# Expert mixture: each half of the first two layers and each bank of the third is handed over by its own count

## The edit

PE waits before each half of the first two layers for that half's bank, and counts each half done. ACT waits for each half and counts each half it has written. In the third layer PE waits before each bank and counts each bank done, and DVE does the same with its adds, two tiles for each bank. In the last unit, which has one bank, that bank counts twice. Waits that need a whole layer (the cut on DVE, the weight loads on SP) now ask for two counts per expert. No computing instruction is added, taken away or moved in its engine's order.

```diff
 # SP
-                                sp.wait_ge(s_l, u * E + k + 1)
+                                sp.wait_ge(s_l, HALVES * (u * E + k + 1))
                                 load_weight(j, k + 2)
...
 # DVE, cut_layer
-                    dve.wait_ge((s_h1, s_h2)[j], m + 1)
+                    dve.wait_ge((s_h1, s_h2)[j], (m + 1) * HALVES)
...
 # DVE, gather_expert
-                    dve.wait_ge(s_l3, n_acc)
                     for i in range(size):
+                        if i % PAIR == 0:
+                            dve.wait_ge(s_l3, n_acc * 2 + (i // PAIR - 1))
                         last = nc.vector.scalar_tensor_tensor(x[:, s, i, :], bank3[i // 2][:, i % 2 * D:(i % 2 + 1) * D], gate[:, s, i, e:e + 1], x[:, s, i, :],
                                                               ALU.mult, ALU.add)
-                    last.then_inc(s_acc, 1)
-                    dve.wait_ge(s_acc, n_acc + 1)
+                        if i % PAIR == PAIR - 1:
+                            last.then_inc(s_acc, QUAD // size)
+                    dve.wait_ge(s_acc, n_acc * 2 + 2)
...
 # ACT, layer
-                    act.wait_ge((s_l1, s_l2)[j], m)
                     for a in range(HALVES):
                         q = e * HALVES + a
-                        last = nc.scalar.activation((h1, h2)[j][:, e % 2, a, 0:size * P], (bank1, bank2)[j][a][:, 0:size * P], ACT.Relu,
-                                                    bias=shift[:, j, q:q + 1], scale=gain[:, j, q:q + 1])
-                    last.then_inc((s_h1, s_h2)[j], 1)
+                        act.wait_ge((s_l1, s_l2)[j], m * HALVES + (a - 1))
+                        nc.scalar.activation((h1, h2)[j][:, e % 2, a, 0:size * P], (bank1, bank2)[j][a][:, 0:size * P], ACT.Relu,
+                                             bias=shift[:, j, q:q + 1], scale=gain[:, j, q:q + 1]).then_inc((s_h1, s_h2)[j], 1)
...
 # PE, wide (first and second layer)
                     for a in range(HALVES):
                         cols = slice(a * P, (a + 1) * P)
-                        last = product(bank[a][:, 0:size * P], lambda k: [w[j][:, e % 2, i, k, cols] for i in range(2)],
-                                       lambda k: [v[:, k, 0:size * P] for v in data])
-                    return last
+                        pe.wait_ge((s_h1, s_h2)[j], (m + e) * HALVES + (a + 1))
+                        product(bank[a][:, 0:size * P], lambda k: [w[j][:, e % 2, i, k, cols] for i in range(2)],
+                                lambda k: [v[:, k, 0:size * P] for v in data]).then_inc((s_l1, s_l2)[j], 1)
...
 # PE, third layer
                             pe.wait_ge(s_cut2, m + (e - 1))
-                            pe.wait_ge(s_acc, m + (e - 1))
                             for i in range(size):
+                                if i % PAIR == 0:
+                                    pe.wait_ge(s_acc, (m + (e - 2)) * 2 + (i // PAIR + 1))
...
-                            last.then_inc(s_l3, 1)
+                                if i % PAIR == PAIR - 1:
+                                    last.then_inc(s_l3, QUAD // size)
```

More of the change, by code:

```diff
@@ L3374, in _ @@
                 dve.wait_ge(s_w, 16 * len(loads))
-                dve.sem_inc(s_acc, 1)
+                dve.sem_inc(s_acc, 2)
                 cut_rows(1, QUAD)
@@ L3451, in _ @@
                 act.wait_ge(s_scale, 1)
-                act.sem_inc(s_h1, 1)
-                act.sem_inc(s_h2, 1)
+                act.sem_inc(s_h1, HALVES)
+                act.sem_inc(s_h2, HALVES)
                 all_units(act, unit)
@@ L3476, in product, with wide @@
                     return last
-                def wide(bank, j, e, data, size):
+                def wide(bank, j, m, e, data, size):
                     for a in range(HALVES):
                         cols = slice(a * P, (a + 1) * P)
-                        last = product(bank[a][:, 0:size * P], lambda k: [w[j][:, e % 2, i, k, cols] for i in range(2)],
-                                       lambda k: [v[:, k, 0:size * P] for v in data])
-                    return last
+                        pe.wait_ge((s_h1, s_h2)[j], (m + e) * HALVES + (a + 1))
+                        product(bank[a][:, 0:size * P], lambda k: [w[j][:, e % 2, i, k, cols] for i in range(2)],
+                                lambda k: [v[:, k, 0:size * P] for v in data]).then_inc((s_l1, s_l2)[j], 1)
                 def unit(n, s, m, tile, size=QUAD, after=QUAD):
@@ L3502, in unit @@
                             weight_here(0, e)
-                            pe.wait_ge(s_h1, m + (e + 1))
-                            wide(bank1, 0, e, (xt_high, xt_low), size).then_inc(s_l1, 1)
+                            wide(bank1, 0, m, e, (xt_high, xt_low), size)
                         if e == 1:
@@ L3512, in unit @@
                             pe.wait_ge(s_cut1, m + e)
-                            pe.wait_ge(s_h2, m + e)
-                            wide(bank2, 1, e - 1, (h1_high[:, (e - 1) % 2], h1_low[:, (e - 1) % 2]), size).then_inc(s_l2, 1)
+                            wide(bank2, 1, m, e - 1, (h1_high[:, (e - 1) % 2], h1_low[:, (e - 1) % 2]), size)
                         if e == 2:
@@ L3524, in unit @@
                             pe.wait_ge(s_cut2, m + (e - 1))
-                            pe.wait_ge(s_acc, m + (e - 1))
                             for i in range(size):
+                                if i % PAIR == 0:
+                                    pe.wait_ge(s_acc, (m + (e - 2)) * 2 + (i // PAIR + 1))
                                 cols = slice(i * P, (i + 1) * P)
                                 last = product(bank3[i // 2][:, i % 2 * D:(i % 2 + 1) * D], lambda k: [v[:, e % 2, k, cols] for v in (h2_high, h2_low)],
-                                               lambda k: [w[2][:, e % 2, i, k, :] for i in range(2)])
-                            last.then_inc(s_l3, 1)
+                                               lambda k: [w[2][:, e % 2, j, k, :] for j in range(2)])
+                                if i % PAIR == PAIR - 1:
+                                    last.then_inc(s_l3, QUAD // size)
                 turn(1, 0, QUAD)
```

## What the kernel has to compute

```python
def _L0_ffn_ref(x, Wr, br, W1, b1, g1, be1, m1, v1, W2, b2, g2, be2, m2, v2, Wo, bo):
    feat = jnp.mean(x, axis=0)                    # x is (1, 6250, 256)
    w = jax.nn.softmax(feat @ Wr + br, axis=-1)
    h = jnp.einsum('bfd,edh->bfeh', x, W1) + b1
    h = jax.nn.relu(_bn(h, g1, be1, m1, v1))
    h = jnp.einsum('bfeh,ehk->bfek', h, W2) + b2
    h = jax.nn.relu(_bn(h, g2, be2, m2, v2))
    y = jnp.einsum('bfeh,ehd->bfed', h, Wo) + bo
    return jnp.einsum('bfed,fe->bfd', y, w)
...
    x = x + _L0_ffn_ref(_layernorm(x, axis=-1)[None], ...)[0]
```

## Where the time went without the edit

| | before |
|---|---|
| median of 3 runs | 6846.1 us |
| lowest, highest | 6841.12, 6858.11 us |
| the profiled execution | 6867.2 us |
| its span | 6865.4 us |
| PE, PEld busy share | 78%, 55% |
| DVE, ACT, POOL busy share | 70%, 60%, 51% |
| mean granted clock | 0.881 |

### One profiled run, no edit

One profiled execution on the slowest core, in us unless ns is written; L12 is line 12 of the kernel. 1 busy time (PEld: TensorE's weight loads), 2 busy tenths in 40 slices (PEclk: granted clock), 3 DMA queues, 4 the chain that ended last, 5 costly groups with the idle time before them and its releaser, 6 DMA issues. The chain is left out here.

```text
span 6865.4 us, 97840 instructions
## 1 busy us (share of the span) xinstructions
PE 5344.3 (78%) x22256; PEld 3755.9 (55%) x22256; DVE 4785.7 (70%) x13168; ACT 4116.3 (60%) x13347; POOL 3522.4 (51%) x3571
## 2 busy tenths in 40 slices
PE   1758888855788888458888869999989787877698
PEld 1634444434555555335555537777774566656446
DVE  5756666685677777847777767777861577777693
ACT  4568888874899898748999964444436322111142
POOL 3377777717777775277777730000000577777401
PEclk8878888876899999669999989999999898888799
DMA  6354445435444443454444435555557544333402
GB/s 182 114 151 137 139 136 142 129 105 152 120 124 124 126 124 96 137 143 123 124 126 122 125 92 170 179 178 192 182 184 267 173 118 125 110 108 101 126 23 76
DMA packets 518787, 927.18 MB, mean 135 GB/s; under 512 B 90059, under 2 KB 352411, under 8 KB 518235
## 3 DMA queue, kind: packets, MB, share of 16 engines
q0 software_dynamic: 166320, 446.82, 23.8%
q1 hardware_dynamic: 352059, 476.43, 21.4%
HBM read 779.84 MB, written 152.30 MB: 136 GB/s over the span
## 5 line engine op out<-in xcount | busy, mean ns | idle before, releaser
L1831 POOL DMA_INDIRECT gm_got<-scratch_feat,keep_src_tab x2490 | 2384.5, 958 | 803.9 <-issue 656.6
L2053 ACT ACTIVATE gm_got<-gm_got 128x64 f32<-128x64 f32 x9804 | 2387.1, 336 | 5.7 <-DVE gm_got L1967 5.3
L2108 PE MATMUL gm_bank<-gm_got,gm_onehot 128*128 128x264 f32 x4980 | 1793.8, 458 | 488.0 <-DVE gat_acc L1991 285.4
L2108 PEld LDWEIGHTS gm_bank<-gm_got,gm_onehot 128*128 128x128 f32 x4980 | 887.6, 211 | 1105.3 <-ACT gm_got L2053 679.0
L1991 DVE TENSOR_TENSOR gat_acc<-gat_acc,gm_bank 128x264 f32 x2490 | 1056.9, 424 | 501.0 <-PE gm_bank L2108 232.9
L1114 POOL DMA_INDIRECT mix1a_got<-scratch_rel_feat,layer_rel_tab x240 | 239.7, 999 | 1418.5 <-issue 1416.9
L1114 POOL DMA_INDIRECT mix1b_got<-scratch_rel_feat,layer_rel_tab x590 | 592.0, 1003 | 190.9 <-issue 187.2
L1998 DVE TENSOR_TENSOR gm_onehot<-gm_iota,keep_dst_tab 128x640 f32<-128x640 f32 x498 | 405.4, 814 | 188.7 <-PE gm_bank L2108 186.3
L1171 PE MATMUL mix1b_m_bank<-mix1b_got,mix1b_onehot 128*128 128x256 f32 x1180 | 383.6, 461 | 154.1 <-DVE layer_acc L1145 128.1
L837 POOL DMA_INDIRECT scratch_first<-gat_scores,keep_first_pos x150 | 212.3, 1416 | 499.6 <-DVE gat_scores L820 458.8
L1171 PEld LDWEIGHTS mix1b_m_bank<-mix1b_got,mix1b_onehot 128*128 128x128 f32 x1180 | 243.4, 225 | 261.5 <-DVE mix1b_onehot L1123 154.2
(11 more groups left out here) (579 smaller groups left out, 9778.4 us busy)
## 6 DMA issues: line engine op xcount, KB each, us to landing
moe_w<-scratch_ffn_cut SPq DMA_DIRECT2D x312, 512.0 KB, 3.3
scratch_rel_feat<-rel_out SPq DMA_DIRECT2D x50, 1024.0 KB, 6.3
gm_got<-scratch_feat,keep_src_tab POOLq DMA_INDIRECT x2490, 2.8
gm_flags<-scratch_flags SPq DMA_DIRECT2D x84, 300.0 KB
scratch_feat<-gf_row SPq DMA_DIRECT2D x50, 260.0 KB, 4.2
gm_x<-scratch_x SPq DMA_DIRECT2D x50, 256.0 KB, 2.9
gf_feat<-scratch_feat SPq DMA_DIRECT2D x50, 256.0 KB, 4.0
gf_old<-scratch_hidden SPq DMA_DIRECT2D x50, 256.0 KB, 4.8
```

What stands on the lines that cost most here:

```text
L1831: nc.gpsimd.indirect_dma_start(out=got[:, place // GROUPS, place % GROUPS * GROUP + j, 0:GAT_ROW], out_offset=None, in_=dram["feat"][layer ...
L2053: last = nc.scalar.activation(rows, rows, ACT.Copy, scale=got[:, b, i, D + h:D + h + 1])
L2108: nc.tensor.matmul(bank[i % BANKS][:, 0:GAT_SUM], onehot[:, i % HOTS, :], got[:, v[1] % B, i, :], start=True, stop=True).then_inc(s_sum, 1)
```

## Timing with the edit

Change in run time: -0.68%.

The kernel after the change takes 6805.4 us (median of 5 runs, 6790.5 to 6811.0) against 6852.0 us before (median of 5, 6841.1 to 6858.1). The ratio is 0.9932, with a 95% interval of 0.9915 to 0.9948: 46.6 us less. The profiled execution has a span of 6800.9 us against 6865.4.

The account below looks back on a forecast made before the run. The prediction took PE as nearest to a bound in the mixture, busy 934 of 1019 us. It summed 3.7 us a unit to 48 us in 13, less some 8: 40 us, to 6806 us, 8 times in 10 between 6782 and 6832.

Parts of the forecast that it names:

- Mid-unit: DVE's nearly unbroken run up to the transposes starts on an activation; it shifts 0.72 us earlier and waits inside only follow.
- The unit's end: PE's 2.32 us gap before the last third layer: about 1.5 us go, 0.72 from activations and 0.83 from entering after two adds.
- The next unit's start: PE's 1.54 us gap before the second expert's first layer: nearly all goes, by gates 0.83 us earlier and one activation, 0.72 us.
- layer 3's adds: At the unit's end the last adds end 0.83 us earlier after PE, and so do the gates.
- The 8 us taken off for extra waits and new limits: Some 8 us off the 48 us gain, for waits placed between adds and activations and other limits that surface.
- The strongest way to the other side: PE's three extra waits per expert, 104 experts, break weight-load overlap: 0.19 us each, 59 against 48 us, 6857 us; doubted.
- the prediction's own sum: In the mixture, 3.7 us saved in each unit, 48 us in 13 units, before some 8 us are taken off.

## Looking back

### Why the prediction was right

The prediction was 6806 us (6782 to 6832), and the kernel takes 6805.4. The direction, the size and most of the mechanism were right. One link of the chain was wrong, though the wait that it was to explain did go, and the clock's share had not been counted.

**The main cause.** PE, the engine nearest to a bound, waited in each unit of the mixture for DVE or ACT to finish a whole layer of which it needed one half. Handing over by halves makes a unit 3.6 us shorter, and there are 13 units. Over ten of them (4,200 matmuls) the stretch fell from 815.7 to 771.4 us. The shortest of the units that follow straight on another, in which the granted clock was 1.00, fell from 79.69 to 76.10 us, and the shortest of the four that begin behind the branch of the loop over the units from 81.05 to 77.46: 3.59 us each time. Of this, in a straight unit, 2.9 us are PE's idle time and 0.7 us its busy time at the full clock. Part of the latter is that a matmul behind a wait is recorded at 0.50 us and one in an unbroken run at 0.39. Over the first nine of the ten units (five straight, four behind the branch) the 3.59 us make 32.3 of the 39.9 us gained (734.4 to 694.5). The clock gave about 8.6 more: PE's busy time beyond that of the shortest units was 11.8 us before and 3.2 after. Longer gaps behind the branch took 1.0 back.

**Mid-unit: right.** The prediction said that DVE's unbroken run up to the transposes starts 0.72 us earlier, and that the waits inside it only follow. In units behind the branch, the time from the second expert's first layer to the transposes is 57.94 us instead of 58.64, 0.70 less, while PE's wait before the transposes grew from 1.3 to 1.9 us. In straight units it is 58.15 instead of 58.59, only 0.44 less, because there DVE stands 0.36 us longer before one instruction of the run.

**The unit's end: right.** Of the gap of 2.32 us before the last third layer, 1.5 us were to go: 0.72 because ACT is done earlier, and 0.83 because PE enters after two adds. It fell by 1.45, to 0.87 us. With only layers 1 and 2 handed over by halves it was 1.84 us, a share of 0.48 instead of 0.72; with only layer 3 by banks it was 1.45, a share of 0.87.

**The next unit's start: the right size for a wrong reason.** The step that failed is "The last adds then end 0.83 us earlier after PE, so the gates do too". With only DVE's adds starting by bank, the kernel takes 6852.4 us, a ratio of 1.0000 to before, and the ten units change by 0.1 us. Before the change the adds and the router's matmuls ended within 0.1 us of each other (4847.95 and 4847.87 us in one unit). Earlier adds therefore didn't bring earlier gates: with the adds by bank DVE stood for 0.81 us until the router's matmuls were done. And the gates were not what PE waited for: in a straight unit ACT was through with them about 2 us before the first expert's product was. The gap of 1.54 us was this product passing through ACT before PE might write the next one into the same banks. It closes whole with layers 1 and 2 by halves and layer 3 as before; with only ACT starting by halves, 0.87 us of it stay. So both shares, 0.67 and 0.87 us, belong to the first layer, and none to the third. Behind the loop's branch the gates do come late (in the kernel after, DVE's first instruction there came 3.4 to 3.9 us after its last, with nothing to wait for that the profile shows). PE's gap there was 2.7 to 2.9 us, and 1.4 to 1.9 us of it stay in all four such units.

**Not predicted: the clock.** In the kernel before, the last third layer ran in 6 of 12 units at a lowered clock, 4.2 to 4.6 us for what takes 3.1. Two windows of 2 us inside such a layer, before the change:

```profile
4354.00:4356.00 2.00, 2.00 (x13) 2.00 (x12) 0.00 (x0) 0.00 (x0) 0.00 (x0) 0.57 0.00 0
4356.00:4358.00 2.00, 2.00 (x13) 2.00 (x12) 0.12 (x1) 0.00 (x0) 0.00 (x0) 0.57 0.00 0
```

PE is busy throughout, at a mean granted clock of 0.57 of 2.4 GHz, which is mostly the 1.2 GHz level; ahead of this layer it had been idle for 2.32 us. In the kernel after, the gap is 0.87 us and none of these 12 layers runs long. But the gap before the transposes has grown to 1.9 to 2.0 us, and behind it the first third layer takes 4.61 us in two units. In all, the granted clock was below 1.00 in seven of the ten units before, and in two after. PE's busy time over the ten units is 15.0 us less for the same matmuls; some 9 us of this are the clock's, and the other 6 belong to the waits that went. With only layer 3 handed over by banks, 10.6 of the 18.3 us gained were PE's busy time, most of it the clock's. The prediction had written that layer 3's adds would give the second half of its part; they gave nothing in sum, and the clock gave it instead. The timeline that the prediction rested on showed it: one of its rows has the last third layer at 4.57 us, and another has as many matmuls of the same shape at 3.11.

The Trainium skill, page "TensorE: Matmul & The Clock Gate", Part 1, says that the throttled clock is the default state and that activity releases it. The trace agrees for the unit shown above: idle, then the lower clock, then 1.00 again from 4358 us on while PE works. It doesn't agree everywhere: with only layers 1 and 2 by halves, the clock also fell (0.50 at 4518 to 4520 us) when PE had worked for some 20 us without a gap. The Trainium skill, same page, section "HAM oscillation — how this bites in real kernels", tells of a kernel in which each burst of matmuls behind a wait starts at the lower clock, so that the wait is paid for a second time. Its waits are longer than the 2.32 us here; these unit ends did the same behind the shorter one, in about half of the cases.

**The 8 us taken off for extra waits and new limits: too much.** The one cost that the runs show is DVE's longer stand before one instruction, 0.36 us in each of five units, 1.8 us in all. It goes with DVE's adds by bank; what makes it is open. The strongest way to the other side was a break between weight load and matmul at each of PE's extra waits, at 0.19 us each. It didn't happen: with all the waits and counts in place and only DVE's adds by bank, the time is the old one (ratio 1.0000, 0.9991 to 1.0010). So the gain was 46.6 us and not the 40 forecast. The waits gave about 47 us (13 times 3.59, an estimate), near the 48 us of the prediction's own sum, and the clock came on top: the mixture fell by 53 us in the profiled executions. That the time still came out within 1 us is in part luck: the kernel before, taken as 6846.1 us from its first three runs, has a median of 6852.0 over five.

**Parts and whole.** Layers 1 and 2 alone gave 21.1 us over the ten units and layer 3 alone 18.3, together 39.4 of 44.3 us. The other 4.9 us came only with both. Of these, 1.5 us are PE's busy time; how the rest divides was not taken apart, and with one profiled execution of each kernel it is within what the clock alone may change.

### What to carry to other kernels

Where two engines pass banks to and fro and each waits for a whole set, a count for each bank is nearly free, and it is worth the time of one half at each wait that ends on the critical engine's path; add up only those. Before a wait is credited to a chain, look in the timeline for what each engine on it would wait for if the link came earlier. Here two plausible links led nowhere: behind earlier adds the gates still waited 0.8 us for the router's matmuls, and the gates were done 2 us before they were needed. And look at how long the same group of matmuls takes behind a gap and without one, since a gap can cost more than its own length.

### What the runs showed of the hardware

In the last third layer of a unit the lower clock went with the length of the gap before it, but not strictly. Over the four kernels with a gap of 1.84 us or 2.32 us there, 29 of 48 such layers ran long; over the three with 0.87 to 1.54 us, none of 36. Two kernels with the same gap of 2.32 us had 6 and 10 long ones of 12. A window inside a long one, of the kernel with only layers 1 and 2 by halves (behind the 1.84 us gap), and one inside the same layer of the kernel with only layer 3 by banks (behind 1.45 us):

```profile
4415.00:4417.00 2.00, 2.00 (x11) 2.00 (x11) 0.00 (x0) 0.00 (x0) 0.00 (x0) 0.50 0.00 0
```

```profile
4342.00:4344.00 2.00, 2.00 (x19) 2.00 (x18) 0.90 (x3) 0.00 (x0) 0.00 (x0) 1.00 0.20 80
```

In both PE is busy for the whole 2 us: it gets through 11 matmuls at a granted clock of 0.50 (1.2 GHz), and 19 at 1.00.

What sets the clock is more than the one gap. With the 2.32 us filled by 10 unneeded matmuls it still fell in five of ten units, and the kernel's ratio to the one before was 0.9994 (0.9985 to 1.0004), where 8 to 18 us had been expected. In the kernel after, it fell behind the 1.93 and 1.96 us before the transposes of two units. And in the kernel with only layers 1 and 2 by halves it fell in this layer, some 20 us behind the last gap, with PE busy in between:

```profile
4515.74 4.38 PE L3476 MATMUL moe_third<-moe_w,moe_cuts 128*128 128x256 f32 x24
```

```profile
4518.00:4520.00 2.00, 2.00 (x11) 2.00 (x11) 1.90 (x2) 0.00 (x0) 0.00 (x0) 0.50 0.00 0
```

Why it falls in some units and not in others with the same gaps stays open.
